# A one-layer decoder on eight cores: two kinds of early loads moved, key weights in quarters, and biases by one-hot columns

## The chip, the cores and the metric

One Trainium2 chip, one program on all 8 of its NeuronCores. Each core computes 2 of the 16 batch entries; the weights are copied to every core. The metric is the device time in microseconds of the slowest core. Engines are named as in the profile: PE (TensorE), DVE (VectorE), ACT (ScalarE), POOL (GpSimd), SP (SyncE, which here only issues DMAs).

## The reference, cut to what matters

```python
# x: (16, 56, 256), ctx: (16, 1500, 256), all fp32
x = x + attention(layernorm(x))          # 16 heads of 128, rotary, masked, biases b_Q b_K b_V
x = x + two_attentions(layernorm(x), ctx)
# inside two_attentions (h = layernorm of its input, fp8 rounding of the factors):
#   core = gqa(ln(q), ln(k), v)              over the 56 tokens, 16 query heads, 8 key heads
#   kx, vx = split(ctx @ w_kv_x.T)           1500 context rows, 8 key heads
#   xout = gqa(ln(qx), ln(kx), vx)
#   out = fp8(concat(core, xout)) @ wproj.T
t = rmsnorm(layernorm(x)) * norm_w
G = softmax of the top 4 of t @ gate_w.T + gate_b, scattered over 16 experts
h = einsum('mh,eoh->emo', t, w1) + b1[:, None, :]
act = a * sigmoid(1.702 * a) * (b + 1)       # a, b: even and odd columns of h, clipped at 7
x = layernorm(x) + einsum over experts of G * (act @ w2.T + b2)
```

## The kernel before, in words

Each core holds its 112 tokens (2 x 56) on partitions. Where fp32 accuracy is wanted from one-pass matmuls, an operand is split in two fp32r parts, `hi` (a copy rounded on ACT) and `lo` (the rest, subtracted on POOL or DVE), and three products are added: hi*hi, hi*lo, lo*hi. Each engine has its own instruction stream, and semaphores join them. The work has four phases, one after the other in each stream.

**Attention phase** (`attention_phase`). A LayerNorm of `x` gives `xn`, PE turns it (`turn_x`, L607), ACT copies it to SBUF as `xT` (L452). Twelve chunks (`project`, L621) multiply `xT` by 512 columns of the q, k and v weights `w`; the bias of chunk n is added by one more matmul (L625) of a selector `sel[:, n, :]` and the split bias rows `b_r`. `sel` is made on POOL (`sel_rows`, L507) and widened on ACT (L448). DVE makes the split bias rows. Beside it runs the first half of the context key work, `KeyUnits`: the 1500 context rows of both entries come in 12 parts of 250 rows (`context` n, SP L165), are split by `ctx_hi` (ACT L172) and `ctx_lo` (POOL L186), and 48 units (`k_project`, PE L218, six matmuls each) give 125 rows x 4 key heads. Of these only the row variances are kept: `k_square` (ACT L179), `k_sums` (DVE L205), and for each part `k_power` (POOL L197). The key weights `wk` come in two halves of 512 KB (`keys` n, SP L431) and are centred for each head (`key_centre`, DVE L545 to L547), split by `key_hi` (ACT L455) and `key_lo` (DVE L551). `keys_turn` keeps a turned copy.

**Cross phase** (`cross_phase`). Twelve more projections (L955) from fp8-rounded sources, LayerNorm for each head, the self-attention of four head groups (`score`, `exp`, `mix`, `smooth` on DVE L926, `quantise` on DVE L103 to L107), and the second half of the key units. Of the context queries only q times the key weights is made: `query` n (PE L982, L987), split by `query_hi` (ACT L843) and `query_lo` (DVE L908). The `store` steps (SP L238) write the deviation rows to DRAM, which `deviations` steps read back widened to all rows (SP L250).

**Context phase** (`context_phase`). 14 chunks of 128 query rows: `score` against the split context (PE L1385, three thirds), `soft` (DVE L1324 to L1330), `exp` (ACT L1226), `scale` (ACT L1233), `turn` (PE L1393), `hi` (ACT L1239) and `lo` (DVE L1339), and `mix` with the context rows themselves (PE L1407). These rows come in 8 parts of 375 KB (`load_C`, SP L1182) into two buffers `stageC`, which lie over the square buffers `sq` of the key units, and are split by `ctx_hi` (ACT L1272) and `ctx_lo` (POOL L1298). `again` loads the context of the second entry a second time; `projection` loads the 16 parts of `wproj`.

**Expert phase** (`expert_phase`). LayerNorm (DVE, with `rstd` by POOL L1582), turned on PE (L1645), read by ACT as `x_hi` (L1553) and `xT`. For each of 16 experts `hidden_layer(e)` does six matmuls (L1656) and a bias matmul (L1660) with `sel[:, e, :]`; then sigmoid gating on DVE and ACT, `turn` (L1666) and `output_layer` (L1673). The bias rows `b_raw` are cleared by POOL (L1577), loaded by SP (L1533, after eight weight loads), rounded on ACT (L1550), and their low part is made on POOL (L1586). In ACT's stream the wait for that load stands ahead of `x_hi`. The weights `w1` come through ten buffers and are split by `w1_upper` (ACT L127) and `w1_lower` (POOL and DVE L134).

What sets the order: the constants with names in capitals are due times in units of one projection or chunk. A function for each phase (`attention_order`, `cross_order`, `context_order`) sorts all steps by them, and each engine runs the steps that concern it in that order; `attention_loads`, `cross_loads` and `context_loads` do so for SP. So a constant changes no work, only the place of a step in the stream of its engine.

```python
    def project(self, pe, u):          # before, L208
        pe.wait_ge(k.cT_lo_done, n + 1)
        if u < UNITS_N:
            pe.wait_ge(k.wk_lo_done, half + 1)
```

Of the kernel before, what the change touches and what calls it, by code (L numbers as in the profile page):

```python
# [47 lines left out]
LO_ROW = 64  # L48
# [90 lines left out]
class KeyUnits:  # L139
# [167 lines left out]
A_VALUES = 1.6  # L307
A_CHUNK_LAGS = {"copy": 0.6, "rotate": 1.09, "rotated": 1.92, "turn": 1.62, "turn_read": 2.06}
A_HEAD_LAGS = {"score": 2.76, "mask": 3.41, "sign": 3.65, "exp": 4.8, "sum": 5.86, "weigh": 5.74, "turn_w": 5.78, "turn_w_read": 6.56, "mix": 7.35, "mix_read": 8.95, "out": 9.99, "add": 11.26}
A_UNIT_LAGS = {"k_project": 0.02, "k_square": 0.81, "k_sums": 1.67}  # L310
A_UNIT_PARTS = ((14, 0.39, 12.14), (10, 12.45, 15.89))
A_POWER_LAG = 6.02

A_CONTEXT = {"key_centre": (-5.7, -0.43), "key_hi": (-0.86, 1.43), "key_lo": (-1.71, 2.86)}
A_SCALES = 6.4
A_PART_LAGS = {"ctx_hi": -3.0, "ctx_lo": -0.18}
A_TURN_KEYS = {"keys_turn": 5.45, "keys_turn_read": 5.65}

# [48 lines left out]
def attention_phase(nc, k):  # L367
    order = attention_order()
    keys = KeyUnits(k)
    with ExitStack() as ctx:  # L370
# [27 lines left out]
        ident_done, sel_done, sel_ready, b_zeroed, b_ready = sig("ident_done"), k.sel_done, k.sel_ready, k.b_zeroed, k.b_ready  # L398
# [23 lines left out]
        def sync(sp):  # L422
            for step, n in attention_loads():
# [16 lines left out]
                if step == "context":  # L440
                    keys.load(sp, n)
# [1488 lines left out]
```

## Time and profile before

| | us |
|---|---|
| three runs | 429.26, 428.83, 416.33 |
| median of them | 428.83 |
| the profiled execution, device time | 414.97 |
| its span, slowest core (core 1) | 413.2 |
| its other cores | 404.1 to 411.7 |

The profiled execution lasts 1.8 us longer than its span, for start and end. The page of the profile counts PE busy for 89% of the span, DVE 58%, ACT 55%, POOL 36%. Rows are from core 1 where nothing else is said. In a row of the timeline the columns are: start in us from the start of the span, duration in us, engine, line, operation, output<-input, shape, how many were merged, and in brackets how long the engine had been idle before and what ended that. A row of the page's groups has the count, the group's busy time and the mean in ns of one, then the idle time before them.

### The profile page before, as it was taken

The numbers are of one execution on the slowest core, as the hardware profiler recorded it, in microseconds if no ns is written. First come the engines' busy times: TensorE is split into PE (matmuls) and PEld (weight loads), VectorE is DVE, ScalarE is ACT, GpSimd is POOL, SyncE is SP. The second block draws the span as 40 slices with busy tenths as digits, with TensorE's granted clock in tenths as the row PEclk, the third lists the DMA queues.
The fourth block names the chain that finished last, engine by engine and source line by source line (L and its number), as shares of the span: only waits on it lengthen the run. The fifth ranks groups of instructions, "written<-read, shape, count | busy, mean of one in ns | idle before, by whom it ended". The sixth has DMA issues, their size and how long they took to land.

```text
span 413.2 us, 5748 instructions; the slowest of 8 cores (404.1 to 413.2 us)
## 1 busy us (share of the span) xinstructions
PE 367.8 (89%) x1943; PEld 293.7 (71%) x1943; DVE 240.4 (58%) x556; ACT 228.5 (55%) x452; POOL 147.2 (36%) x130
## 2 busy tenths in 40 slices
PE   3599999997999999878698999999999997188997
PEld 1257676875756666666577999997999897166775
DVE  2846757552674767842464366346336575469995
ACT  2434764731858765550876567456655755275652
POOL 1343648465446636700302012001310154355640
PEclk9799999998999999899899999999999999779999
DMA  6936243611652320005599423233650039999200
GB/s 139 346 90 209 46 186 95 234 51 26 144 161 104 103 102 0 2 1 130 124 192 229 142 76 112 76 75 76 190 187 1 29 102 301 300 333 348 75 2 11
DMA packets 21132, 53.20 MB, mean 129 GB/s; under 512 B 2816, under 2 KB 7888, under 8 KB 20976
## 3 DMA queue, kind: packets, MB, share of 16 engines
q1 hardware_dynamic: 21104, 52.84, 43.5%
q8 instruction: 16, 0.26, 0.3%
q14 instruction: 12, 0.10, 0.1%
HBM read 52.62 MB, written 0.21 MB: 128 GB/s over the span
## 4 chain that ended last, share of the span: by engine, by line
PE 59%; DMA 11%; DVE 10%; ACT 8%; POOL 5%; issue 4%; SPq 2%; DVEq 0%; ACTq 0%; POOLq 0%
PE banks L218 12%; PE banks L1407 10%; PE banks L1385 10%; DMA sq<-ctx_dram 6%; PE banks L1656 5%; PE banks L1393 3%; PE banks L955 3%; PE banks L621 3%; PE banks L1673 3%; POOL krs L197 2%; DMA stageT<-ctxT_dram 2%; DMA sq<-w_dram 2%; DMA d_b_raw<-b_dram 2%; PE banks L987 1%; ACT c_P L1226 1%
## 5 line engine op out<-in xcount | busy, mean ns | idle before, releaser
L1339 DVE TENSOR_TENSOR PT_lo<-banks,PT_hi 125x512 fp32r<-125x512 f32 x42 | 27.8, 684 | 37.1 <-ACT PT_hi L1239 37.0
L1239 ACT ACTIVATE PT_hi<-banks 125x512 fp32r<-125x512 f32 x42 | 24.1, 595 | 41.0 <-PE banks L1393 41.0
L1298 POOL TENSOR_TENSOR c_c_lo<-sq,c_c_hi 125x768 fp32r<-125x768 f32 x8 | 14.7, 1842 | 87.0 <-ACT c_c_hi L1272 87.0
L1407 PE MATMUL banks<-PT_hi,c_c_hi 125*128 125x256 f32 (+1 forms) x144 | 44.3, 307 | 0.2 <-issue 0.2
L205 DVE TENSOR_REDUCE kss<-sq 125x4 f32<-125x512 f32 x48 | 32.5, 681 | 18.7 <-ACT sq L179 18.5
L1407 PE MATMUL banks<-PT_lo,c_c_hi 125*128 125x256 f32 (+1 forms) x144 | 43.3, 300 | 0.0
L1407 PE MATMUL banks<-PT_hi,c_c_lo 125*128 125x256 f32 (+1 forms) x144 | 43.3, 300 | 0.0
L179 ACT ACTIVATE sq<-banks 125x512 f32<-125x512 f32 x48 | 28.7, 598 | 22.1 <-PE banks L218 22.1
L197 POOL TENSOR_TENSOR krs<-kss,mhalf 125x16 f32<-125x16 f32 x12 | 35.5, 2962 | 1.0
L1385 PE MATMUL banks<-cT_hi,q_hi 128*128 128x500 f32 x84 | 34.5, 411 | 0.6 <-ACT rows L233 0.6
L1393 PE MATMUL banks<-ident,c_P 128*125 128x128 f32 x168 | 25.4, 286 | 9.1 <-ACT c_P L1233 8.5
L1385 PE MATMUL banks<-cT_hi,q_lo 128*128 128x500 f32 x84 | 33.0, 393 | 0.0
L1385 PE MATMUL banks<-cT_lo,q_hi 128*128 128x500 f32 x84 | 32.9, 392 | 0.0
L1393 PEld LDWEIGHTS banks<-ident,c_P 128*125 128x125 f32 x168 | 22.8, 194 | 12.7 <-ACT c_P L1233 11.3
L1233 ACT ACTIVATE c_P<-c_P,c_rsum 128x500 f32<-128x500 f32 x42 | 28.4, 705 | 3.2 <-DVE c_rsum L1334 3.2
L1324 DVE CUSTOM_DVE_ANT_0 c_P<-banks,inv_dev 128x1500 f32<-128x1500 f32 x12 | 20.6, 1720 | 13.6 <-PE banks L1385 13.6
L1407 PEld LDWEIGHTS banks<-PT_hi,c_c_hi 125*128 125x128 f32 x144 | 27.2, 189 | 0.7 <-issue 0.4
L1407 PEld LDWEIGHTS banks<-PT_lo,c_c_hi 125*128 125x128 f32 x144 | 27.3, 190 | 0.5
L1407 PEld LDWEIGHTS banks<-PT_hi,c_c_lo 125*128 125x128 f32 x144 | 27.3, 189 | 0.0
L621 PE MATMUL banks<-w,a_xT 128*112 128x512 f32 x48 | 25.9, 667 | 1.0 <-DMA w<-w_dram 1.0
L218 PE MATMUL banks<-wk_hi,PT_hi 128*125 128x512 f32 x48 | 22.6, 471 | 2.0 <-POOL PT_lo L186 2.0
L218 PE MATMUL banks<-wk_hi,cT_hi 128*125 128x512 f32 x48 | 20.4, 424 | 4.4 <-DVE wk_lo L551 4.4
(297 smaller groups left out, 922.2 us busy)
## 6 DMA issues: line engine op xcount, KB each, us to landing
w<-w_dram SPq DMA_DIRECT2D x24, 512.0 KB, 6.4
d_w_raw<-w_dram SPq DMA_DIRECT2D x8, 512.0 KB, 9.1
d_w<-w_dram SPq DMA_DIRECT2D x16, 256.0 KB, 9.7
stageT<-ctxT_dram SPq DMA_DIRECT2D x15, 250.0 KB, 7.8
sq<-ctx_dram SPq DMA_DIRECT2D x8, 375.0 KB
stageT<-proj_w_dram SPq DMA_DIRECT2D x9, 256.0 KB, 5.1
spare<-attn_wo_dram SPq DMA_DIRECT2D x4, 512.0 KB, 6.6
sq<-w_dram SPq DMA_DIRECT2D x4, 512.0 KB, 10.5
```

Of the source, the lines that this page charges most:

```text
L179: act.activation(k.sq[u % 4], k.p_keys[u % 2][0:TT_C], ACT.Square, scale=float(D) ** -0.5).then_inc(k.k_squared, 1)
L197: pool.tensor_tensor(out, sums, half, ALU.pow).then_inc(k.k_powed, 1)
L205: dve.tensor_reduce(out, k.sq[u % 4], AX_X, ALU.add).then_inc(k.k_summed, 1)
L218: ins = pe.matmul(k.p_keys[u % 2][0:TT_C].rearrange("p g e -> p (g e)"), x[:, kc, t0:t0 + TT_C], w[:, kc, half * CH:(half + 1) * CH], star ...
L621: pe.matmul(k.pj[n % 2], xT[:, kc, :], k.w[n % NW][:, kc, :], start=kc == 0, stop=False)
L1233: act.mul(at, at, rsum[:, i % 4:i % 4 + 1]).then_inc(scaled, 1)
L1239: act.activation(k.PT_hi[0:TT_C, SLOT_OF[i], 4 * r:4 * r + 4, :], turned_at(i, r), ACT.Copy).then_inc(PT_hi_done, 1)
L1339: dve.tensor_tensor(k.PT_lo[0:TT_C, at[0], at[1], :], turned_at(i, r), k.PT_hi[0:TT_C, at[0], at[1], :].bitcast(F32), ALU.subtract).then_i ...
L1385: ins = pe.matmul(scores(i)[:, t, :], x[:, kc, b, m * QR:(m + 1) * QR], c[:, kc, :], start=n == 0, stop=n == len(terms) - 1)
L1393: ins = pe.transpose(turned_at(i, r)[:, a, :], P[i % 2][:, j * TT_C:(j + 1) * TT_C], k.ident[:])
L1407: ins = pe.matmul(mixed_at(n, kc), c[:, j, kc * 128:(kc + 1) * 128], p[0:TT_C, slots(n), j, :], start=j == 0 and t == 0, stop=j == NT_C - ...
L1656: pe.matmul(ph[e % NPH][:], x[:, kc, :], w[e % R1][:, kc, :], start=n == 0, stop=False)
```

## The change

1. The two halves of the key weights and context part 0 are issued by ACT at the head of its stream, ahead of everything, and no longer by SP.
2. Key weights are centred and split by quarters (one of the two contraction blocks of one half) instead of halves. The first unit of each half waits for each operand just ahead of the matmul that reads it.
3. The first two loads of context rows are issued by SP in the cross phase, ahead of the second `store` step, once all `k_sums` are done; the context phase starts with part 2.
4. Bias matmuls of both phases take a one-hot column `k.hot[:, e:e+1]`, widened by a stride of zero, on 48 partitions instead of the selectors `sel`. POOL's clearing and selector step and ACT's widening step go. In the expert phase the bias rows are loaded first of all (three loads of 16 rows); ACT rounds them and `upper(EARLY)` follows ahead of the wait for the turned `x`; POOL makes their low part ahead of `rstd`. The bias matmul is the first of an expert instead of the last, and those of the first four experts stand between the turning of `x` and the first hidden layer.
5. The due times are others. Sorted, they move these steps: ACT runs `ctx_hi` 0 ahead of `turn_x`, and `ctx_hi` 1 ahead of `copy` 0; DVE runs `sum` 3 of the attention two `k_sums` earlier; DVE runs `smooth` 3 ahead of `quantise` 2, which now stands between `query_lo` 0 and 1, with `quantise` 3 between `query_lo` 2 and 3; `store` 0 stands ahead of `context` 9; in the context phase SP loads `again` 0 first and `projection` 0 and 1 after the last `deviations`. POOL's order in the context phase is the same, PE's nearly.

```diff
@@ KeyUnits.project
-        pe.wait_ge(k.cT_lo_done, n + 1)
-        if u < UNITS_N:
-            pe.wait_ge(k.wk_lo_done, half + 1)
+        first_of_half = u < UNITS_N and tile == 0
+        if not first_of_half:
+            pe.wait_ge(k.cT_lo_done, n + 1)
@@
+            if first_of_half:
+                pe.wait_ge(k.wk_lo_done if w is k.wk_lo else k.wk_hi_done, KC * half + kc + 1)
+                pe.wait_ge(k.cT_lo_done if x is lo else k.cT_hi_done, n + 1)
@@ attention_phase, scalar
-            act.wait_ge(sel_done, 1)
-            act.activation(sel, sel_rows[:].unsqueeze(2).to_broadcast([T2, NA, T2]), ACT.Copy).then_inc(sel_ready, 1)
+            act.dma_start(wk_half(wk_raw, 0), wk_half(k.d_ctx_wk, 0)).then_inc(wk_loaded[0], 16)
+            keys.load(act, 0)
+            act.dma_start(wk_half(wk_raw, 1), wk_half(k.d_ctx_wk, 1)).then_inc(wk_loaded[1], 16)
@@ attention_phase, tensor
-                    pe.matmul(k.pj[n % 2], sel[:, n, :], b_r, start=False, stop=True).then_inc(k.projected, 1)
+                    pe.matmul(k.pj[n % 2], k.hot[:, n:n + 1].to_broadcast([HOT, T2]), b_r, start=False, stop=True).then_inc(k.projected, 1)
@@ due times, some of them
-A_HEAD_LAGS = {"score": 2.76, "mask": 3.41, "sign": 3.65, "exp": 4.8, "sum": 5.86, "weigh": 5.74, "turn_w": 5.78, "turn_w_read": 6.56, "mix": 7.35, "mix_read": 8.95, "out": 9.99, "add": 11.26}
+A_HEAD_LAGS = {"score": 2.65, "mask": 3.92, "sign": 3.67, "exp": 4.82, "sum": 5.43, "weigh": 5.74, "turn_w": 5.78, "turn_w_read": 6.51, "mix": 7.48, "mix_read": 8.81, "out": 10.17, "add": 11.26}
-A_PART_LAGS = {"ctx_hi": -3.0, "ctx_lo": -0.18}
+A_PART_LAGS = {"ctx_hi": -3.76, "ctx_lo": 0.16}
...
-C_CONTEXT_LOADS = (-0.4, 0.08, 0.13, 2.09, 4.24, 5.83, 8.0, 9.9)
+C_CONTEXT_LOADS = (-0.15, 1.73, 2.94, 6.03, 8.06, 10.27)
@@ cross_phase, sync
                 if step == "store":
+                    if n == B - 1:
+                        sp.wait_ge(k.k_summed, NU)
+                        for p in range(2):
+                            sp.dma_start(k.stageC[p], k.d_ctx[0, :, PC * p:PC * (p + 1), :]).then_inc(k.c_loaded[p], 16)
                     keys.store_rows(sp, n)
@@ expert_phase, sync
             sp.wait_ge(k.mixed, MIX_STEPS * len(GROUPS))
+            for row in (0, E, LO_ROW):
+                sp.dma_start(b_raw[row:row + E, :], k.d_b1).then_inc(b_loaded, 16)
             load_w1(sp, k, EARLY)
@@
-                    sp.wait_ge(b_zeroed, 2)
-                    for row in (0, LO_ROW):
-                        sp.dma_start(b_raw[row:row + E, :], k.d_b1).then_inc(b_loaded, 16)
@@ expert_phase, scalar
-            act.wait_ge(sel_done, 2)
-            act.activation(sel[:], sel_rows[:].unsqueeze(2).to_broadcast([128, E, T2]), ACT.Copy).then_inc(sel_ready, 1)
-            act.wait_ge(b_loaded, 64)
+            act.wait_ge(b_loaded, 32 + 48)
             act.activation(b_r[:], b_raw[:], ACT.Copy).then_inc(b_copied, 1)
+            upper(EARLY)
             act.wait_ge(x_turned, 3)
@@ expert_phase, gpsimd
-            pool.wait_ge(k.out_done, len(GROUPS))
-            pool.memset(b_raw[:], 0.0).then_inc(b_zeroed, 1)
-            pool.wait_ge(k.projected_out, 1)
-            pool.tensor_tensor(sel_rows[:], k.ident[:, 0:E], k.ident[:, LO_ROW:LO_ROW + E], ALU.add).then_inc(sel_done, 1)
+            pool.wait_ge(b_copied, 1)
+            pool.wait_ge(k.w1_lo_done[0], EARLY)
+            pool.tensor_tensor(b_r[LO_ROW:], b_raw[LO_ROW:], b_r[LO_ROW:].bitcast(F32), ALU.subtract).then_inc(b_ready, 1)
+            pool.wait_ge(b_ready, 2)
             pool.wait_ge(k.ln_var, 3)
             pool.tensor_tensor(rstd[:], ve[:], k.mhalf[0:T2, 0:2], ALU.pow).then_inc(k.ln_rstd, 1)
@@ expert_phase, tensor
+            def hidden_bias(e):
+                pe.matmul(ph[e % NPH][:], k.hot[:, e:e + 1].to_broadcast([HOT, T2]), b_r[:], start=True, stop=False)
...
+            pe.wait_ge(b_ready, 2)
+            for e in range(NPH):
+                hidden_bias(e)
             pe.wait_ge(x_hi_done, KC)
             hidden_layer(0)
```

## Rows read from the trace of the kernel before

**Rows 1.** Page of the profile: span, granted clock in 40 slices, one group

```profile
span 413.2 us, 5748 instructions; the slowest of 8 cores (404.1 to 413.2 us)
...
PEclk9799999998999999899899999999999999779999
...
L205 DVE TENSOR_REDUCE kss<-sq 125x4 f32<-125x512 f32 x48 | 32.5, 681 | 18.7 <-ACT sq L179 18.5
```

**Rows 2.** Spans and granted clocks of the cores, core 2

```profile
core 2: 411.7 us, clock 0.963
```

**Rows 3.** Timeline of the start

```profile
2.60 0.68 SPq L431 DMA_DIRECT2D spare<-ctx_wk_dram  x1
...
6.09 0.36 ACT L452 ACTIVATE a_xT<-banks 128x224 f32<-128x224 f32 x1 [2.33 <-PE banks L607]
...
7.04 3.73 PE L621 MATMUL banks<-w,a_xT 128*112 128x512 f32 x4 [0.99 <-DMA w<-w_dram]
...
10.32 1.22 DVE L545 TENSOR_REDUCE a_w_mean<-spare 128x8 f32<-128x1024 f32 x1 [1.85 <-DMA spare<-ctx_wk_dram]
...
12.51 0.62 ACT L172 ACTIVATE cT_hi<-stageT 128x500 fp32r<-128x500 f32 x1 [6.06 <-DMA stageT<-ctxT_dram]
...
15.59 0.76 PE L218 MATMUL banks<-wk_hi,cT_hi 128*125 128x512 f32 x1 [4.40 <-DVE wk_lo L551]
...
18.28 3.38 PE L621 MATMUL banks<-w,a_xT 128*112 128x512 f32 x4
...
23.52 1.88 PE L621 MATMUL banks<-w,a_xT 128*112 128x512 f32 x4
```

**Rows 4.** Timeline of the seam between attention and cross phase

```profile
86.51 0.93 POOL L527 TENSOR_TENSOR sc<-sc,sm 112x448 f32<-112x448 f32 x1 [9.73 <-DVE sm L592]
...
94.26 2.93 POOL L197 TENSOR_TENSOR krs<-kss,mhalf 125x16 f32<-125x16 f32 x1
...
98.37 0.50 PE L218 MATMUL banks<-wk_hi,PT_hi 128*125 128x512 f32 x1 [2.00 <-POOL PT_lo L186]
...
99.90 0.63 PE L218 MATMUL banks<-wk_hi,PT_hi 128*125 128x512 f32 x1
...
100.33 0.63 PE L218 MATMUL banks<-wk_lo,PT_hi 128*125 128x512 f32 x1
```

**Rows 5.** Timeline, where the first context query waits

```profile
170.65 0.58 PE L982 MATMUL banks<-vec,spare 128*128 128x1 f32 x4 [1.94 <-DVE b_y L926]
```

**Rows 6.** Timeline of the start of the context phase

```profile
187.15 11.84 SPq L1182 DMA_DIRECT2D sq<-ctx_dram  x3
...
192.53 0.21 DVE L1330 TENSOR_SCALAR c_ebias<-qb,c_mx 128x1 f32<-128x1 f32 x1
...
195.90 0.84 ACT L1272 ACTIVATE c_c_hi<-sq 125x768 fp32r<-125x768 f32 x1 [10.10 <-DMA sq<-ctx_dram]
...
199.26 2.07 PE L1393 MATMUL banks<-ident,c_P 128*125 128x128 f32 x8 [4.82 <-ACT c_P L1233]
...
226.05 0.70 PE L1393 MATMUL banks<-ident,c_P 128*125 128x128 f32 x4 [1.45 <-ACT c_P L1233]
```

**Rows 7.** Timeline of core 2, PE, same stage

```profile
199.90 2.07 PE L1393 MATMUL banks<-ident,c_P 128*125 128x128 f32 x8 [5.33 <-ACT c_P L1233]
```

**Rows 8.** Timeline of the start of the expert phase

```profile
354.33 0.72 POOL L1582 TENSOR_TENSOR d_rstd<-d_ve,mhalf 112x2 f32<-112x2 f32 x1
...
355.81 0.64 PE L1645 MATMUL banks<-ident,d_xn 112*128 112x112 f32 x2 [3.33 <-DVEq L295]
...
361.54 0.63 ACT L1550 ACTIVATE d_b_r<-d_b_raw 128x512 fp32r<-128x512 f32 x1 [5.43 <-DMA d_b_raw<-b_dram]
...
362.31 1.28 POOL L1586 TENSOR_TENSOR d_b_r<-d_b_raw,d_b_r 64x512 fp32r<-64x512 f32 x1 [7.26 <-ACT d_b_r L1550]
...
362.71 1.19 PE L1656 MATMUL banks<-q_hi,d_x_hi 128*112 128x512 f32 x2 [6.27 <-ACT d_x_hi L1553]
```

**Rows 9.** Timeline of core 2, PE, same stage

```profile
360.88 1.19 PE L1656 MATMUL banks<-q_hi,d_x_hi 128*112 128x512 f32 x2 [4.19 <-ACT d_x_hi L1553]
```

More of the change, by code:

```diff
@@ L429, in sync @@
                         sp.dma_start(b_raw[row:row + NA, :], k.d_attn_b).then_inc(b_loaded, 16)
-                if step == "keys":
-                    sp.dma_start(wk_half(wk_raw, n), wk_half(k.d_ctx_wk, n)).then_inc(wk_loaded[n], 16)
                 if step == "tables":
@@ L439, in sync @@
                     load_weights(sp, k, n)
-                if step == "context":
+                if step == "context" and n > 0:
                     keys.load(sp, n)
@@ L668, in attention_phase @@
         return Phase(sync, scalar, gpsimd, vector, tensor)
[L671 to L687 removed]
+X_VALUES = 1.42
+X_SOURCE_LAGS = {"source": -6.69, "source_q": -2.91, "source_s": -0.76}
+X_CHUNK_LAGS = {"stats": 0.22, "power": 0.6, "apply": 1.51, "turn": 1.93, "turn_read": 2.34}
+X_HEAD_LAGS = {"score": 2.12, "greatest": 2.67, "exp": 2.92, "sum": 2.78, "weigh": 3.44, "turn_w": 3.19, "turn_w_read": 3.86, "mix": 4.71, "smooth": 4.84, "quantise": 6.81}
+X_QUERY_LAGS = {"stats": 0.54, "power": 0.84, "apply": 1.58, "turn": 2.68, "turn_read": 2.98}
+X_SPLIT_LAGS = {"query": 3.62, "query_hi": 3.63, "query_lo": 3.64}
+X_UNIT_LAGS = {"k_project": -0.07, "k_square": 0.87, "k_sums": 1.76}
+X_UNIT_PARTS = ((8, -12.1, -1.75), (16, -1.66, 10.44))
+X_POWER_LAG = 6.06
+X_PART_LAGS = {"ctx_hi": -2.32, "ctx_lo": -1.96}
+X_WEIGHT_LEAD = 8.7
+X_PART_LOADS = (-16.32, -8.46, -3.71)
+X_DEVIATION_LOADS = (-13.91, -9.85)
+X_STORES = (-16.81, 22.08)
+X_TURN = -8.57
 X_ROWS_AT = (-NX, 5 * NX)
@@ L1034 @@
 NPC = NT_C // PC
-C_SCORE = (-0.2, 0.0, 0.06)
-C_TURN = (0.94, 1.11, 1.28)
-C_HI = (0.87, 1.08, 1.22)
-C_LO = (0.87, 1.12, 1.16)
-C_CHUNK_LAGS = {"soft": -0.05, "exp": 0.61, "sum": 0.53}
-C_SCALE = (0.62, 0.69, 0.94)
+C_SCORE = (-0.27, 0.0, 0.07)
+C_TURN = (0.92, 1.11, 1.16)
+C_HI = (0.88, 1.17, 1.22)
+C_LO = (0.9, 1.12, 1.16)
+C_CHUNK_LAGS = {"soft": 0.09, "exp": 0.61, "sum": 0.53}
+C_SCALE = (0.76, 0.8, 0.94)
 C_LATE = (0.62, 0.62, 0.23)
@@ L1078, in context_loads @@
     steps = [(i - C_DEVIATION_LEAD, "deviations", i) for i in range(2, NCHUNK)] + [(C_WV, "values", 0)]
-    for name, times in (("context", C_CONTEXT_LOADS), ("again", C_AGAIN_LOADS), ("projection", spread(*C_PROJECT_LOADS))):
-        steps += [(time, name, n) for n, time in enumerate(times)]
+    for name, times, first in (("context", C_CONTEXT_LOADS, 2), ("again", C_AGAIN_LOADS, 0), ("projection", spread(*C_PROJECT_LOADS), 0)):
+        steps += [(time, name, first + n) for n, time in enumerate(times)]
     return in_order(steps)
@@ L1655, in hidden_layer @@
                         pe.wait_ge(x_ready, 1)
-                    pe.matmul(ph[e % NPH][:], x[:, kc, :], w[e % R1][:, kc, :], start=n == 0, stop=False)
-                if e == 0:
-                    pe.wait_ge(b_ready, 2)
-                    pe.wait_ge(sel_ready, 2)
-                pe.matmul(ph[e % NPH][:], sel[:, e, :], b_r[:], start=False, stop=True).then_inc(hidden, 1)
+                    ins = pe.matmul(ph[e % NPH][:], x[:, kc, :], w[e % R1][:, kc, :], start=False, stop=n == len(terms) - 1)
+                ins.then_inc(hidden, 1)
             def turn(e):
@@ L1750, in decoder_layer @@
         k.rsm = sb(whole, "rsm", [128, 2 * NH])
+        k.hot = sb(whole, "hot", [HOT, E], F32R)
         k.mhalf = sb(whole, "mhalf", [128, 2 * G])
```

110 lines of the change are left out of this document (46 added, 64 removed).

## The prediction

> **What bounds the kernel now.** I read the page first. The span is 413.2 us, and PE is granted full clock in most of its slices; the low ones are the second, two in the middle and two near the end [rows 1]. Since PE is busy in 89% of the span, time can be won only where PE stands still, and after a standstill it runs at the lower clock level for a while. So the next views are the timelines around PE's idle times, in order of time. There are five, and the reader is to see in each which engine ended the wait.
>
> Start. PE's first projection is over at 10.8, then PE stands 4.40 us for `wk_lo` and begins the first key unit at 15.59 [rows 3]. Behind that stand late loads: key weights at 10.32, context part 0 at 12.51. And PE is slow again: the second projection takes 3.38 us, the third 1.88, the same four matmuls at 1.2 and at 2.4 GHz.
>
> Seam of attention and cross phase. PE waits 2.00 us for the low part of context part 6, which POOL reaches only after three `k_power` of 2.93 us in a row, and these began late because POOL had idled 9.73 us for DVE's sum. After the wait PE runs at the lower clock: starts 0.43 us apart at 99.90 and 100.33 [rows 4].
>
> Queries. PE waits 1.94 us for DVE L926, `smooth` 3 [rows 5].
>
> Start of the context phase. ACT waits 10.10 us for the context rows that SP issued at 187.15, splits them at 195.90, and only then can do `exp` 0, whose bias was ready at 192.74. PE waits 4.82 us for it on core 1, and once more 1.45 us at 226.05 for a late part [rows 6]; on core 2 the first of these waits is 5.33 us [rows 7].
>
> Start of the expert phase. PE turns `x` at 355.81 and waits 6.27 us for `x_hi`. ACT stands in the wait for the bias rows until 361.54 [rows 8]. On core 2 the wait is 4.19 us [rows 9].
>
> In between PE has no idle rows of weight, so each of these waits moves the end by nearly its size. The metric is the slowest core, and core 2 (411.7, [rows 2]) is so near to core 1 that the expert wait, which is smaller there, has to be counted on it.
>
> **The change part by part.** The sum is made on core 2, with the rows of core 1 where the stage is alike on both.
>
> Start, by ACT's loads. `keys` 0 was issued at 2.60 [rows 3]; ACT can issue it at its first moment, some 1.8 us earlier, beside SP's `x` and `w`. The bytes to be moved ahead of the first unit stay the same, and so do the DMA engines. What is new in ACT's stream is that `ctx_hi` 0 stands ahead of the copy of `xT`. So the first projection starts no earlier than the landing of part 0 plus 0.62 and 0.36 and the hops between, some 1.2 us. Were the landing still 12.51, the projection would start at 13.7, run at the lower clock for its 3.7 us, and be followed without a pause by unit 0 (1.4), the second projection at full clock (1.9) and unit 1: this would begin near 21, where it begins now after 18.28 + 3.38. That is a gain of 0 to 0.5, and the lower end is -1, because `copy` 0 now stands behind `ctx_hi` 1. If the 1.8 us of earlier issue come through to part 0 (an estimate: a landing at 10.7 or a little before), the projection starts near 11.5 and the gain is 2.5 to 3. The other end is a landing at the time of `w` (7.04), worth 5. I take 2.5. The quarters cost nothing: `key_lo` of both quarters is due some 2 us after `xT`, and PE is then still in its first projection of 3.7 us. Without that cover they would cost what DVE's extra small operations take, under 1 us. The selectors' removal frees POOL and ACT where both are idle, and the one-hot matmul streams the same 512 columns: 0 both.
>
> By the Trainium skill (Trainium Kernel Development and Optimization, the notes on DMAs from SP, ACT and POOL), DMAs issued by several engines run on the same 16 DMA engines and interleave, and this saves only the issue time. By that rule the start is worth the 1.8 us of earlier issue at most, and the sum would be 401.2. The trace of before has one queue alone and can't tell.
>
> Seam. `sum` 3 goes two `k_sums` forward, 0.681 us each [rows 1], and the waits between them. POOL was idle for it, so all its chain comes forward, by 1.4 at least. PE's wait is 2.00 and can't give more. What is late next is ACT's split of part 6 and PE's own `out` 3, which both end about when the wait would. I take 2.0, and 1.0 for the slow clock behind it (eight or so matmuls at 0.43 apart, which cost near 0.2 each more than at full clock): 3.0, bounds 1.0 and 3.6. `context` 9 now waits for `store` 0, some 3 us later; its cover is that ACT used it 10 us after its issue.
>
> Queries. `smooth` 3 no longer waits for a quantisation, worth up to 1.94. The quantisation then stands between the first two `query_lo`, and the next between the third and the fourth, on which PE's queries wait. I take 1.0, bounds 0 and 2.
>
> Context phase. Parts 0 and 1 are issued when the last square is summed, more than 10 us before their use, with the DMA engines free. So ACT splits part 0 at once, and `exp` 0 starts at 192.8 instead of 196.7: 3.9 on core 1, which leaves 0.9 of the 4.82 [rows 6]. With the same 0.9 left, core 2 gains 4.4 of 5.33 [rows 7]. The slow clock after the wait (eight transposes in 2.07 us) gives 0.6. Next late could be `soft` 1 or its deviations; these loads come forward too, as SP no longer waits for a buffer before them. The third wait, 1.45 at 226.05, was a part stuck behind other loads; core 2 doesn't have it, so it counts only for core 1. Core 2: 5.0, bounds 3 and 6. The wait for all sums that SP gets holds up only `store` 1 behind it, which is due later anyway. The two projection loads that move behind `deviations` 13 have 20 us until their split: 0.
>
> Expert phase. The bias rows come first, so ACT's wait ends before `x` is turned, and the split of w1 2 fits in ahead of it. But POOL makes the bias's low part (1.28) ahead of `rstd`, where it had two small steps: `rstd` comes 0.7 later than 354.33. Then four bias matmuls at the lower clock, 0.43 each, stand between the turning and the first hidden layer: turning 0.64, bias 1.7, and DVE's low part of w1 0 ends about then. So on both cores the first hidden layer starts near 3.0 after the turning starts. Core 1: 355.81 + 0.7 + 3.0 = 359.5 for 362.71. Core 2: turning began 0.64 before 360.88 - 4.19 = 356.69, at 356.05; plus 3.7 is 359.75 for 360.88. The bias matmul that left the first layer gives 0.4 more. Core 1 gains 3.6, core 2 1.5; bounds 0 and 3.6. From there on PE is full, and all cores take the same time.
>
> **The sum.** Core 2: 2.5 + 3.0 + 1.0 + 5.0 + 1.5 = 13.0, so 398.7. Core 1: 2.5 + 3.0 + 1.0 + (3.9 + 0.6 + 1.45) + 3.6 = 16.1, so 397.1. Slowest 398.7, plus 1.8 outside the span: 400.5, against 414.97 of the profiled execution. That execution lies near the lowest run shown (416.33), not near the median (428.83); two of the three runs are 3% above it, and the sum says nothing of what made them so.
>
> **The rivals.**
>
> The DMA engines bound the start (0.18). For it: in the start they are the ones that release DVE and ACT both times [rows 3]. Against it: early bytes were held back by the order of one queue. The gain of 2.5 becomes 0, or 403.0.
>
> By the Trainium skill (DMA: Bandwidth & Descriptors, Queues, rings and completion order), each DMA engine takes turns between the queues at packet granularity, so neither queue is put off entirely; by it part 0 would land between the two ends taken above. No row of before shows two queues.
>
> The new places in the streams replace the waits that they remove, at the seam and in the queries (0.12). For it: both gains come from one step that passes others on DVE. Against it: POOL's 9.73 idle. The gains 3.0 and 1.0 go, and 404.5 is left.
>
> The bias rows still come late (0.08). They are queued behind two w1 loads of 512 KB. If they land as late as 358, the low part and now also `rstd` wait, and the first layer starts near 365 instead of 359.75: 405.7. Landing before 353.5 it costs nothing. Against it: ahead of them there is now a third of what was there before.
>
> Two or three of these at once (0.13): 409.
>
> Slower than before (0.04): the lower clock spreads. Place: context phase, where PE would be full for more than 100 us. Price: half of each microsecond at 1.2 GHz (3.38 against 1.88). From 29 us of it on all 14.5 are gone, from 46 us the kernel is slower by 2%, 423. For it speak only the runs 3% above; against it that this stage is at full clock now.
>
> That ACT's loads are not issued early is excluded by their place, ahead of any wait.
>
> **How the numbers follow.** Forecast 0.45. A measurement of this kernel tells about 2% from no change, here 8.3 us, so 406.7 is the limit. Faster by over 2%: forecast 0.45, start 0.18, streams 0.09 of 0.12, late bias 0.03 of 0.08: 0.75. Within 2%: 0.03 + 0.05 + 0.13 = 0.21. Slower 0.04. The low end is all terms near their upper bounds, 5.5 below: 395. The upper end takes in the rivals to 409 and a run that stands above the profiled one as those of before do, 3% on 400.5, or 413: I set 414.
>
> **What would show it.** First key unit right behind the first projection, at full clock, and unit 1 at 19; the wait before L218 at the seam gone or under 0.5; no wait of 1.9 before L982; ACT L1272 not waiting for a DMA at the context start and PE's wait there near 1; `d_b_r` before the turning and the first L1656 3 us after it. Wrong would be a first projection later than 13, a bias rounding after 354, or waits of more than 3 us at new places of the cross phase.

## The result: 0.9% faster, where 3.5% was forecast

| | us |
|---|---|
| before, median of 12 runs (lowest) | 421.94 (411.74) |
| after, median of 12 runs (lowest) | 410.00 (408.94) |
| after / before | 0.9908, 95% interval 0.9884 to 0.9931 |
| profiled execution of after (before) | 410.05 (414.97) |
| its span on the slowest core (before) | 408.2 (413.2) |

The profiled execution became 4.9 us shorter instead of 14.5. The 0.9% is clear of the noise of the runs but far smaller than forecast; the time lies inside the range given, near its upper end. The median of before is raised by executions in which the cores of one die ran at a lower clock; the ratio compares only executions without that. First the page of after, three lines:

```profile
span 408.2 us, 5763 instructions; the slowest of 8 cores (406.0 to 408.2 us)
...
PEclk9999999999999999998999999999999999589999
...
q10 hardware_dynamic: 816, 1.30, 1.6%
```

The granted clock is full almost everywhere, the low slices of the middle are gone and two near the end are left [rows 1], the cores lie within 2.2 us of each other where they lay within 9, and there is a second DMA queue with 1.30 MB, ACT's. So most of what the waits cost went. The time did not follow, and the timelines of after, in the order of the prediction, say where. The start, core 1:

```profile
1.42 0.60 ACTq L165 DMA_DIRECT2D stageT<-ctxT_dram  x1
...
11.81 0.42 DVE L542 CAST q_lo<-a_b_raw 48x512 fp32r<-48x512 f32 x1 [5.66 <-DMA a_b_raw<-attn_b_dram]
...
12.66 0.62 ACT L172 ACTIVATE cT_hi<-stageT 128x500 fp32r<-128x500 f32 x1 [8.73 <-DMA stageT<-ctxT_dram]
13.19 0.34 ACT L456 ACTIVATE a_xT<-banks 128x224 f32<-128x224 f32 x1
...
13.58 3.75 PE L625 MATMUL banks<-w,a_xT 128*112 128x512 f32 x4 [6.62 <-ACT a_xT L456]
...
17.77 0.50 PE L221 MATMUL banks<-wk_hi,cT_hi 128*125 128x512 f32 x1
...
19.26 1.88 PE L625 MATMUL banks<-w,a_xT 128*112 128x512 f32 x4
```

Context part 0 is issued 2.5 us earlier and lands when it did before (12.66 for 12.51). The small bias rows, for which DVE waits, land at 11.8 for 7.3; the row of before, core 1:

```profile
7.32 0.43 DVE L538 CAST q_lo<-a_b_raw 112x512 fp32r<-112x512 f32 x1 [2.08 <-DMA a_b_raw<-attn_b_dram]
```

The first projection runs at 13.58, later than the 13 that the prediction named as the sign of its being wrong; behind it the clock is full (second projection 1.88 us for 3.38). The seam, core 1:

```profile
88.11 0.93 POOL L531 TENSOR_TENSOR sc<-sc,sm 112x448 f32<-112x448 f32 x1 [6.08 <-DVE sm L596]
...
98.25 1.98 PE L660 MATMUL banks<-spare,a_zT 128*112 128x256 f32 x8 [0.63 <-ACT a_zT L492]
99.99 0.49 PE L221 MATMUL banks<-wk_hi,PT_hi 128*125 128x512 f32 x1
```

No wait stands in front of the last line, where 2.00 us stood [rows 4], and none of 1.94 us in front of the queries [rows 5], which core 1 of after begins at 169.06. But 99.99 is later than the 98.37 of before, as the attention phase ahead of it had become longer. The start of the context phase and of the expert phase, core 2:

```profile
167.59 1.73 SPq L789 DMA_DIRECT2D sq<-ctx_dram  x2
...
181.65 0.83 ACT L1280 ACTIVATE c_c_hi<-sq 125x768 fp32r<-125x768 f32 x1
...
192.93 1.30 PE L1401 MATMUL banks<-ident,c_P 128*125 128x128 f32 x8 [0.94 <-ACT c_P L1241]
...
346.59 0.70 POOL L1585 TENSOR_TENSOR d_rstd<-d_ve,mhalf 112x2 f32<-112x2 f32 x1 [0.50 <-DVEq L295]
347.37 1.26 POOL L134 TENSOR_TENSOR q_lo<-w_raw_late,q_hi 128x512 fp32r<-128x512 f32 x1
...
347.52 1.26 DVE L276 TENSOR_SCALAR d_xn<-x,d_rstd,d_shift 112x256 f32<-112x256 f32 x1
...
348.89 0.64 PE L1644 MATMUL banks<-ident,d_xn 112*128 112x112 f32 x2 [4.09 <-DVEq L298]
...
351.44 1.20 PE L1660 MATMUL banks<-q_hi,d_x_hi 128*112 128x512 f32 x2
```

The first two loads of rows are issued 14 us before ACT splits them, ACT doesn't wait for them, and PE's wait is 0.94 for 5.33 [rows 7]; the first expert layer stands 2.55 us behind the turning, for 4.8 before [rows 9]. By 351.44 core 2 is 9.4 us ahead of its 360.88. At its last output layer it is 5.7 ahead (401.30 for 406.98): nearly four are lost where nothing seemed to change, in the experts. Here is one expert of the kernel before, timeline of core 1, PE:

```profile
380.52 0.39 PE L1660 MATMUL banks<-d_b_r,d_sel 128*112 128x512 f32 x1
380.76 0.36 PE L1666 MATMUL banks<-ident,d_act_f 112*128 112x112 f32 x2
380.95 1.03 PE L1673 MATMUL banks<-d_w,d_aT 128*112 128x256 f32 x4
381.63 0.81 PE L1656 MATMUL banks<-PT_hi,d_x_hi 128*112 128x512 f32 x2
...
383.21 0.39 PE L1660 MATMUL banks<-d_b_r,d_sel 128*112 128x512 f32 x1
```

And one of after, the same view:

```profile
378.03 1.03 PE L1674 MATMUL banks<-d_w,d_aT 128*112 128x256 f32 x4
378.99 0.48 PE L1648 MATMUL banks<-d_b_r,hot 48*112 48x512 f32 x1
379.39 0.72 PE L1660 MATMUL banks<-q_hi,d_x_hi 128*112 128x512 f32 x2
...
382.04 0.48 PE L1648 MATMUL banks<-d_b_r,hot 48*112 48x512 f32 x1
```

No idle time is printed in either, yet an expert takes 2.69 us before (380.52 to 383.21) and 3.05 after (378.99 to 382.04). The bias matmul is behind it: the matmuls of L1673 are followed 0.68 us after their start, those of L1674 only after 0.96, and the bias matmul itself by the next after 0.40 for 0.24. The weight loads of after say why (engine PEld, same stretch):

```profile
378.99 0.17 PEld L1648 LDWEIGHTS banks<-d_b_r,hot 48*112 48x112 f32 x1 [0.34 <-issue]
379.39 0.27 PEld L1660 LDWEIGHTS banks<-q_hi,d_x_hi 128*112 128x112 f32 x2 [0.24 <-issue]
```

Each begins in the same moment as its matmul, after a gap, while other loads run ahead under the matmul before. The same is seen at L629 in the attention phase: projection, bias and key unit take 3.71 us for 3.34. So it is 0.37 us for each of 12 matmuls there and 0.36 for each of 16 in the experts, 10.2 us in all.

The table sums up all cores: means of eight cores in the one profile of each kernel, each stage from the start of the first (or last) row of a line to that of the next. The last three columns are experiments, below.

| stage (us) | before | after | after_rows112 | before_rows48 | before_ctx_early |
|---|---|---|---|---|---|
| first key unit starts at | 14.9 | 16.7 | 16.7 | 15.5 | 15.5 |
| to the last attention score (L637, after L641) | 57.2 | 59.4 | 57.0 | 60.0 | 57.4 |
| to key unit 24 (the wait of the seam is in it) | 24.9 | 22.7 | 22.7 | 24.9 | 24.9 |
| to the first cross projection | 17.5 | 15.7 | 15.7 | 17.1 | 17.1 |
| to the first score (with the queries) | 69.3 | 67.3 | 67.4 | 70.2 | 70.6 |
| to the first mix (context start) | 28.9 | 25.1 | 24.7 | 28.4 | 24.0 |
| to the last mix | 126.9 | 126.6 | 126.6 | 127.0 | 126.6 |
| to the first hidden layer | 18.4 | 17.8 | 17.1 | 18.8 | 18.1 |
| to the last output layer | 46.2 | 50.8 | 45.1 | 50.9 | 46.1 |
| sum | 404.2 | 402.2 | 392.8 | 412.8 | 400.2 |

### The profile page after: what moved, and what is told of

Read it like the earlier page. It is cut to its first block, busy times and chain, and to the rows that moved or that the text cites. A ratio compares the mean times of both kernels' runs of the same rounds, so it can differ in the third digit from the quotient of the medians.

```text
span 408.2 us, 5763 instructions; the slowest of 8 cores (406.0 to 408.2 us)
## 1 busy us (share of the span) xinstructions
PE 373.0 (91%) x1943; PEld 289.5 (71%) x1943; DVE 246.6 (60%) x564; ACT 226.5 (55%) x452; POOL 142.1 (35%) x128
## 4 chain that ended last, share of the span: by engine, by line
PE 66%; DVE 15%; ACT 6%; DMA 6%; issue 3%; POOL 2%; SPq 1%; DVEq 0%; POOLq 0%; ACTq 0%
PE banks L1415 13%; PE banks L221 11%; PE banks L1393 11%; PE banks L1660 6%; PE banks L1401 4%; PE banks L625 3%; PE banks L963 3%; PE banks L1674 3%; DMA a_b_raw<-attn_b_dram 2%; DMA sq<-w_dram 2%; DMA w<-w_dram 2%; PE banks L660 2%; PE banks L1648 2%; ACT c_P L1234 2%; DVE c_P L1332 1%
## 5 line engine op out<-in xcount | busy, mean ns | idle before, releaser
L1306 POOL TENSOR_TENSOR c_c_lo<-sq,c_c_hi 125x768 fp32r<-125x768 f32 x8 | 14.9, 1864 | 78.3 <-ACT c_c_hi L1280 78.3
L205 DVE TENSOR_REDUCE kss<-sq 125x4 f32<-125x512 f32 x48 | 32.4, 681 | 14.5 <-ACT sq L179 14.3
L625 PE MATMUL banks<-w,a_xT 128*112 128x512 f32 x48 | 24.4, 632 | 6.7 <-ACT a_xT L456 6.5
L1234 ACT ACTIVATE c_P<-c_P,c_ebias 128x1500 f32<-128x1500 f32 x14 | 21.7, 1550 | 13.7 <-DVE c_ebias L1338 13.7
L1401 PE MATMUL banks<-ident,c_P 128*125 128x128 f32 x168 | 24.2, 278 | 4.6 <-ACT c_P L1241 3.4
L963 PE MATMUL banks<-w,b_xq 128*112 128x512 f32 x48 | 22.6, 594 | 0.7 <-ACT tok L831 0.7
```

The costliest lines, as they stand in the source:

```text
L205: dve.tensor_reduce(out, k.sq[u % 4], AX_X, ALU.add).then_inc(k.k_summed, 1)
L625: pe.matmul(k.pj[n % 2], xT[:, kc, :], k.w[n % NW][:, kc, :], start=kc == 0, stop=False)
L963: ins = pe.matmul(k.pj[n % 2], xq[:, X_SOURCE[kind], kc, :], k.w[(NA + n) % NW][:, kc, :], start=kc == 0, stop=kc == KC - 1)
L1234: act.activation(P[i % 2][:], P[i % 2][:], ACT.Exp, scale=SCALE, bias=ebias[:, i % 2:i % 2 + 1], accum_out=esum[:, i % 4:i % 4 + 1]).then_ ...
L1401: ins = pe.transpose(turned_at(i, r)[:, a, :], P[i % 2][:, j * TT_C:(j + 1) * TT_C], k.ident[:])
```

## The experiments

Twelve kernels ran, each beside the kernel before on the same chip; ratios are to that. Where kernels that were measured on different chips are compared, it is by these ratios and by stages.

### What the bias matmul costs

Theory A: the few partitions. Rival B: the stride of zero. Rival C: the new place. `after_rows112` pads the operands of the changed kernel; the added rows of the one-hot column are zero:

```diff
-LO_ROW, HOT = 32, 48
+LO_ROW, HOT = 32, 112
@@ expert_phase, sync
-            for row in (0, E, LO_ROW):
+            for row in range(0, HOT, E):
```

> The changed kernel with the bias operands on 112 partitions instead of 48, the one-hot column still widened by a stride of zero. In the traces, a projection with its bias and a key unit takes 3.71 us in the changed kernel and 3.34 before, and an expert 3.05 us for 2.69; that is 0.37 for each of 28 bias matmuls, 10.2 us. Theory A, that the small number of partitions costs it (the weight load of such a matmul starts only when the matmul before it has ended, and so does the one behind it): all 0.37 go, an expert takes 2.69 us and the kernel is about 10 us faster than the changed one, near 400. Theory B, that the stride of zero costs it: nothing changes, an expert stays at 3.05 us. Theory C, that the new place of the bias matmul as the first of its group costs it: nothing changes in the experts, and as the attention phase has kept the old place, its 3.71 would be unexplained.

Measured: 402.98 us (median), ratio 0.9706 (0.9654 to 0.9758). Core 1, PE; an expert takes 2.70 us, and L1674 is followed after 0.67:

```profile
381.78 1.03 PE L1674 MATMUL banks<-d_w,d_aT 128*112 128x256 f32 x4
382.45 0.59 PE L1648 MATMUL banks<-d_b_r,hot 112*112 112x512 f32 x1
...
385.15 0.58 PE L1648 MATMUL banks<-d_b_r,hot 112*112 112x512 f32 x1
```

The one-hot column with its stride of zero, and its place, are still there; B and C fall. In the table the sum is 9.3 us below that of after. The other way round, `before_rows48` takes nothing of the change but the number of rows:

```diff
-LO_ROW = 64
+LO_ROW = 32
@@ both phases, tensor
-                    pe.matmul(k.pj[n % 2], sel[:, n, :], b_r,
+                    pe.matmul(k.pj[n % 2], sel[0:48, n, :], b_r[0:48],
-                pe.matmul(ph[e % NPH][:], sel[:, e, :], b_r[:],
+                pe.matmul(ph[e % NPH][:], sel[0:48, e, :], b_r[0:48],
```

> The kernel before with one thing of the change: both bias matmuls read 48 partitions of the same dense selectors and bias rows (low part in rows 32 to 47). No stride of zero, no other order, same loads. Theory A: each of 28 bias matmuls costs 0.37 more, an expert 3.05 us for 2.69, a projection with bias and unit 3.7 for 3.34; 8 to 10 us slower than before, since a part of the 12 in the attention phase may be hidden by waits. Theory B and C: no change.

Measured: 423.77 us, ratio 1.0194 (1.0129 to 1.0259), 8.6 us more in the table. Core 1, PE:

```profile
393.99 0.62 PE L1656 MATMUL banks<-q_hi,d_x_lo 128*112 128x512 f32 x2
394.55 0.48 PE L1660 MATMUL banks<-d_b_r,d_sel 48*112 48x512 f32 x1
394.95 0.41 PE L1666 MATMUL banks<-ident,d_act_f 112*128 112x112 f32 x2
...
397.55 0.48 PE L1660 MATMUL banks<-d_b_r,d_sel 48*112 48x512 f32 x1
```

An expert takes 3.00 us. Of the 4.1 us that eleven such matmuls could cost between the first key unit and the last score of the attention phase, 2.7 show (60.0 for 57.2). PE's idle time in that stage fell from 0.7 us to nothing, so half of the rest went into waits that were there; the other 0.7 is not explained. Two sizes between tell where the step lies.

> The changed kernel with the bias operands on 64 partitions. It asks where the step lies. If the cost is one of half the array (64 rows or fewer), this is as slow as the changed kernel: an expert at 3.05 us, total within 1 us of it. If the cost falls with each row that is used, an expert comes to some 2.97 us (a fourth of the way from 48 rows to 112) and the total is 2.5 us less.

> The changed kernel with bias operands on 80 partitions. 48 and 64 rows both took 3.05 us an expert, 112 and 128 took 2.69. If the cost is one of half the array, 80 rows is as fast as 112: 2.69 us an expert and a total near that of after_rows112. If it falls with rows, it lies between.

Measured with 64 rows: 411.01 us, ratio 0.9924 (0.9887 to 0.9962); with 80: 401.97 us, ratio 0.9725 (0.9680 to 0.9770). Core 1, PE, with 64 rows:

```profile
382.74 0.48 PE L1648 MATMUL banks<-d_b_r,hot 64*112 64x512 f32 x1
...
385.79 0.48 PE L1648 MATMUL banks<-d_b_r,hot 64*112 64x512 f32 x1
```

And with 80:

```profile
382.51 0.59 PE L1648 MATMUL banks<-d_b_r,hot 80*112 80x512 f32 x1
...
385.20 0.58 PE L1648 MATMUL banks<-d_b_r,hot 80*112 80x512 f32 x1
```

3.05 us and 2.69. It is no slope but a step, somewhere between 64 and 80 rows. So a matmul on 48 or 64 rows among matmuls on 112 and 128 costs 0.36 to 0.37 us here. With 64 rows its weight load and the next one have the gaps of 0.34 and 0.25 us again, with 80 rows they have none: the loads stop running ahead, as they would if the array had to be empty before such a matmul and again behind it. The Trainium skill (TensorEngine Tiling (Array Packing), Tiling Modes, Key Properties) has the rule: "Changing tiling mode (not just tile) drains the TensorE", with modes of 128, 64 and 32 rows. The step and the gaps agree with it, if a matmul on at most 64 rows falls into a mode of its own, which no run here shows directly; by it the price of 28 such matmuls stood to be asked for ahead of the run.

### The context loads alone

`before_ctx_early` is the kernel before with part 3 of the change.

> The kernel before with one part of the change: the first two loads of context rows are issued in the cross phase ahead of the second store, once all sums are done. My theory: the wait of 4.8 to 5.3 us ahead of the first L1393 falls to about 1, and the whole comes down by 4 to 5 us, plus up to 1.4 on cores with the later wait. Rival, another wait takes its place (deviations, which now stand behind 750 KB on the same queue): ACT's wait for the rows goes, but PE's first turning comes less than 2 us earlier.

Measured: 409.05 us, ratio 0.9854 (0.9802 to 0.9907), so 1.5% of the time, or 6 us. Core 2, PE:

```profile
195.75 1.30 PE L1397 MATMUL banks<-ident,c_P 128*125 128x128 f32 x8 [0.97 <-ACT c_P L1237]
```

The wait ahead of the first turning of `c_P` is 0.97 us for 5.33, on all eight cores, and the stage from first score to first mix falls from 28.9 to 24.0. No other wait took its place; the stage ahead of it is 1.2 us longer, by a lower clock on some cores (see below, at the queries). This part alone brought as much as the whole change, or more.

### The start

`r112_sp_issues` gives the three early loads back to SP at their due places (those lines are left out here); everything else is `after_rows112`.

```diff
@@ attention_phase, scalar
-            act.dma_start(wk_half(wk_raw, 0), wk_half(k.d_ctx_wk, 0)).then_inc(wk_loaded[0], 16)
-            keys.load(act, 0)
-            act.dma_start(wk_half(wk_raw, 1), wk_half(k.d_ctx_wk, 1)).then_inc(wk_loaded[1], 16)
```

> The changed kernel with bias operands on 112 rows (after_rows112), and the two halves of the key weights and context part 0 issued by SP at their due places again instead of by ACT. In the changed kernel part 0 is issued 2.5 us earlier than before and lands at the same 12.5 to 12.7, and the small bias rows land at 11.8 for 7.3. Theory, two queues share the same engines: here the bias rows land near 7.3 again and DVE's first L549 runs at about 10.3, while part 0 lands near 12.5; the first projection stays near 13.5 and the whole within 1 us of after_rows112. Rival, the second queue hides issue time: part 0 lands later than 13.5 here and the kernel is over 1 us slower than after_rows112.

Measured: 402.78 us, ratio 0.9668 (0.9613 to 0.9722), not to be told from after_rows112. Core 0:

```profile
6.82 0.43 DVE L541 CAST q_lo<-a_b_raw 112x512 fp32r<-112x512 f32 x1 [1.28 <-DMA a_b_raw<-attn_b_dram]
...
10.11 0.69 DVE L548 TENSOR_REDUCE a_w_mean<-spare 128x4 f32<-128x512 f32 x1 [2.14 <-DMA spare<-ctx_wk_dram]
```

Bias rows and key weights land at 6.8 and 10.1 again; ACT has part 0 at 12.02. The mean over the cores of ACT's first split is 11.6 us in the kernel before and 11.6 in the one after; that of the bias rows is 6.8 and 10.7. In the changed kernel the second queue made nothing land sooner that was needed, and made the small load of the first queue late, and `w` too: its first load lands at 9.8 in the mean of the cores for 6.3 before. At the last score of the attention phase this kernel is 1.6 us ahead of after_rows112 in the mean of the cores (72.0 for 73.6). But three kernels below with the same start as after_rows112 come there at 72.7 to 73.0, so that 0.7 to 1.6 is all that can be said; in the total it is inside the intervals. In `r112_turn_bias_first`, ACT copies `xT` before it splits part 0, and SP loads the bias rows first of its weights.

> after_rows112 with ACT's copy of xT ahead of the split of part 0, and SP's bias rows issued ahead of the first projection weights. If the wait of PE until 13 (for ACT, which stands before part 0) costs time, the first projection starts at 7 to 8 and the first key unit by 15, so that all later work is 2 us earlier. If what bounds the start is the landing of part 0 and key weights, the first key unit stays near 17, runs after a pause at the lower clock, the second projection takes 3.4 us for 1.9, and the kernel is 1 to 2 us slower than after_rows112.

Measured: 402.09 us, ratio 0.9668 (0.9619 to 0.9718). Core 1, PE:

```profile
10.63 0.62 ACT L172 ACTIVATE cT_hi<-stageT 128x500 fp32r<-128x500 f32 x1 [3.90 <-DMA stageT<-ctxT_dram]
...
13.53 3.72 PE L625 MATMUL banks<-w,a_xT 128*112 128x512 f32 x4 [7.20 <-DMA w<-w_dram]
```

Neither expectation was right. ACT's copy ran at 6.37, and PE still stood until 13.53, now for the projection weights `w`. They were there by 7.04 with one queue [rows 3], and at 10.4 to 13.5 with two, over the cores of this kernel, where SP issues them behind the bias rows. In the changed kernel, where SP issues them first, they land at 7.5 to 10.6. So with another order of ACT alone its first projection could have begun near 9.8 in the mean instead of 12.5, but not near 7: bytes of key weights went ahead of bytes of `w`. And the second queue can bring what it carries early: part 0 is split here at 9.4 in the mean of the cores, for 11.6, and the first key weights land at 7.7 for 9.7; `w` pays for it. What is moved in all differs little: by 10 us from the start the DMA engines of a core had moved 1.6 MB in the mean before and after, and 1.7 MB here. The first key unit comes 0.9 us earlier here than in after_rows112 on average (15.7), the last attention score 1.5 (72.1); against the three kernels with the same start it is 0.5 and 0.6 to 0.9.

### Seam and queries

`r112_dve_due_back` has three due times of before in `after_rows112`; PE's, ACT's and POOL's orders stay.

```diff
-"exp": 4.82, "sum": 5.43,
+"exp": 4.82, "sum": 5.86,
@@ cross phase
-"smooth": 4.84, "quantise": 6.81
+"smooth": 4.97, "quantise": 5.89
```

> after_rows112 with three due times of before (sum, smooth, quantise), which changes the order on DVE alone: the attention's sums stand behind one or two more k_sums again, smooth 3 behind the quantisation of the group before. If the seam and query gains come from these places, the stretch from the last projection of the attention phase to the first of the cross phase grows from 46.1 to 48.4 us (as before the change), the one from there to the first context query from 53.4 to 54.8, and the total by 3 to 4 us. If they come from POOL's free time or the early loads instead, both stretches stay.

Measured: 404.17 us, ratio 0.9751 (0.9688 to 0.9814). In the total, where 3 to 4 us were expected, that is 0.5% above after_rows112, and the intervals overlap. The queries lose 1.2 us (53.4 to 54.5), near the 1.4 expected. The seam loses 0.6 where 2.3 were expected; core 1, PE:

```profile
97.15 0.50 PE L221 MATMUL banks<-wk_hi,PT_hi 128*125 128x512 f32 x1 [0.33 <-POOL PT_lo L186]
```

The expectation took a wrong landmark (the last projection, which the new due times have moved past an `out` of 1.7 us) and a wrong distance: `sum` 3 stands behind one `k_sums` again here, and behind two in the kernel before. The second one of before had its own wait in front of it, on DVE of core 1:

```profile
84.14 0.69 DVE L205 TENSOR_REDUCE kss<-sq 125x4 f32<-125x512 f32 x1 [0.99 <-ACT sq L179]
```

0.99 + 0.69 for it and 0.6 for the other are 2.3, and from the last attention `out` to key unit 24 all kernels of before have 3.98 us, those with the new due times 1.74, this one 2.32. So the run shows 0.6 us of the seam's gain to be the place of `sum` 3, as predicted; the other 1.7 is read from the rows of before and not shown by a run of its own. The lower clock behind the wait (17.5 us to the first cross projection for 15.7) did not come back with a wait of 0.33.

### POOL's order at the start of the expert phase

`r112_rstd_first` puts POOL's `rstd` ahead of the low part of the bias rows; `r112_pool_holds` lets POOL wait, after `rstd`, for DVE's normalised `x`.

> after_rows112 with POOL's rstd of the expert LayerNorm ahead of the low part of the bias rows, as before the change. In after_rows112 on core 2 rstd starts at 344.99 where DVE was ready at 343.5, and DVE's L276 beside POOL takes 1.26 us for 0.41. Theory: the turning of x comes about 1.3 us earlier and the first hidden layer as much, unless the low part (now later) holds up the first bias matmuls; total 0.5 to 1.3 us less. Rival, the low part was not what rstd waited for: no change of the 5.4 us that PE idles ahead of L1644.

> after_rows112 with POOL waiting, after rstd, until DVE has normalised x, before it starts the low part of w1 2. It asks why DVE's L276 takes 1.26 us there and 0.41 before the change. Theory, DVE's TENSOR_SCALAR doesn't run while POOL reads and writes SBUF: L276 takes 0.41, and x is turned 0.85 us earlier. Rival, DVE is slow for another reason (memory traffic of the weight loads): L276 stays above 1 us.

Measured: 404.2 us, ratio 0.9723 (0.9667 to 0.9780), and 402.12 us, ratio 0.9678 (0.9642 to 0.9715). Neither is to be told from after_rows112 in the total. Core 2 of `r112_pool_holds`:

```profile
344.86 0.41 DVE L276 TENSOR_SCALAR d_xn<-x,d_rstd,d_shift 112x256 f32<-112x256 f32 x1
...
345.46 1.27 POOL L134 TENSOR_TENSOR q_lo<-w_raw_late,q_hi 128x512 fp32r<-128x512 f32 x1 [0.83 <-POOL d_rstd L1585]
345.61 1.27 DVE L276 TENSOR_SCALAR d_xh<-x,d_rstd,d_shift 112x256 f32<-112x256 f32 x1
```

The theory on L276 holds: 0.41 us with POOL waiting, 1.27 for the next of the same shape, which starts 0.15 behind POOL's instruction and ends 0.15 behind it. All eight cores show the pair, and from L276 to the turning it is 0.5 us for 1.3. On core 5 of after_rows112 DVE starts first, 0.11 ahead of POOL: its L276 keeps its 0.41 us, and POOL's instruction takes 1.43 for 1.26. The time is only moved, as `xh` and what DVE has behind it are late instead: from turning to first hidden layer it is 2.8 us for 2.2. With `rstd` first the way from the last mix to the turning shrinks by 0.3 us on average, and PE then waits 0.55 us for DVE's low part of w1; nothing is won.

### Together

`r112_one_queue_best` has 112 rows, loads by SP alone, `xT` copied first, `rstd` first; `r112_two_queue_best` is `r112_turn_bias_first` with `rstd` first.

> after_rows112 with the early loads issued by SP alone, ACT's copy of xT ahead of the split of part 0, and rstd ahead of the low part of the bias rows. By my reading of the start, the first projection begins near 7 (w lands there with one queue, at 11 to 13 with two), the first key unit follows the landing of part 0 near 15, and the attention phase ends as early as in r112_sp_issues or up to 1 us earlier; with 0.8 us from rstd the total is 1 to 2 us under after_rows112. Against it: the pause before the first unit brings back the lower clock, worth 1.5 us.

> r112_turn_bias_first with rstd ahead of the low part of the bias rows: its start (last attention projection on average 1.5 us earlier than in after_rows112) and 0.8 us from rstd; 1 to 2 us under after_rows112, near 400.

Measured: 400.09 us, ratio 0.9688 (0.9611 to 0.9765), and 401.51 us, ratio 0.9708 (0.9651 to 0.9765). Core 2 of the first, PE:

```profile
6.15 3.60 PE L624 MATMUL banks<-w,a_xT 128*112 128x512 f32 x4 [0.45 <-ACT a_xT L455]
...
13.79 0.79 PE L221 MATMUL banks<-wk_hi,cT_hi 128*125 128x512 f32 x1 [3.81 <-ACT wk_hi L458]
...
17.34 3.05 PE L624 MATMUL banks<-w,a_xT 128*112 128x512 f32 x4
```

The first key unit starts at 13.4 on average for 16.7, and 1.2 of the 3.3 us are gone by the last attention score (58.2 us for 57.0): behind the pause of 3.81 us the clock is the lower one (second projection 3.05 us for 1.88). The spans are 394.9 to 396.9 us for 395.3 to 399.4. Against both kernels every version with more than 64 rows is ahead; among themselves the intervals overlap.

## Why the prediction was wrong, point by point

**The step that failed** is the sentence that costs the bias matmuls: "the one-hot matmul streams the same 512 columns: 0 both". It counted columns and not rows. The cost is 0.36 to 0.37 us for each of 28 matmuls, 10.2 us, of which 9.3 show in the mean of the cores. Forecast and result are 9.6 us apart. The range of bounds gave this term no width at all. With 112 rows and all else left as it was, core 2 comes 12.3 us earlier to its last output layer (394.69 for 406.98), where 13.0 had been summed up. That the two are so near is partly chance: the other terms miss in both directions.

**Start**: forecast 2.5 us gained, bounds -1 to 5. With 112 rows the last attention score of core 2 comes 1.2 us later (74.6 for 73.5), in the mean of the cores 1.5. The four kernels with this start and 112 rows lie at 72.7 to 73.6 in that mean, the two with the start of before at 72.1 and 72.8: the start gained nothing, and how much it lost is open. The first rival, that the DMA engines bound the start, is what the runs show, with a turn that it did not have: `w` and the bias rows fell back. The rule cited from the Trainium skill (Trainium Kernel Development and Optimization, Key Constraints: issuing from several engines saves issue time alone) gave 1.8 at most and was nearer than the estimate taken, and still too high. The rule of the Trainium skill on turns between the queues (DMA: Bandwidth & Descriptors, Queues, rings and completion order) put part 0 between 7.04 and 12.51; in the mean it landed at 11.6 as before, and at 9.4 where SP issued `w` later; what the trace shows of that rule besides is the first queue's small load waiting beside the other's large ones.

**Seam**: forecast 3.0 (2.0 for the wait, 1.0 for the clock), measured 4.0 on core 2: 2.2 for the wait and 1.8 for the clock (17.5 to 15.7 us). The mechanism was right, and the clock's term too small by its own working: eight matmuls at near 0.2 each make 1.6, and 1.0 was taken. On core 2 of before nine start 0.43 apart, which makes the 1.8; the granted clock over the 70 matmuls behind the wait is 0.90 before and 1.00 after. The place of `sum` 3 is shown by a run for 0.6 of the 2.2 alone.

**Queries**: forecast 1.0 within 0 to 2. From the first cross projection to the first query core 2 gains 1.4, and another 1.5 from there to the first score. The second was not in the sum: it is clock. The windows view has a line for each stretch: the window, its length, the busy time of PE, PEld, DVE, ACT and POOL with their counts, then PEclk, the DMA share and GB/s. Core 0 of before:

```profile
169.00:182.00 13.00, 11.41 (x72) 9.96 (x72) 8.29 (x23) 7.58 (x15) 5.88 (x5) 1.00 0.01 2
```

Core 2 of before:

```profile
170.70:185.00 14.30, 12.75 (x72) 11.29 (x72) 8.15 (x23) 7.47 (x15) 5.68 (x5) 0.88 0.01 2
```

Core 3 of `before_ctx_early`:

```profile
170.00:187.00 17.00, 15.80 (x72) 14.29 (x72) 8.13 (x23) 7.82 (x15) 5.66 (x5) 0.70 0.13 47
```

The same 72 matmuls behind the same wait of 1.94 us, and windows of 13.0, 14.3 or 17.0 us that hold them. In `before_ctx_early` two of the eight cores took 18.2 us from query to first score, and which core it hits is not settled by anything here. A standstill of PE is a risk beside its own length; without the wait every core of after takes 13.98 us from query to score.

**Context phase**: forecast 5.0 on core 2, bounds 3 to 6; measured 4.9 from first score to first mix (30.31 to 25.46), and by the part alone. On core 1 the late part at 226.05 went as well, 1.7 us.

**Expert phase**: forecast 1.5 on core 2 and 3.6 on core 1 up to the first hidden layer; measured 0.5 and 1.8 (from the last mix). The bias rows are in time, as said (first hidden 2.55 us behind the turning, forecast 3.0), and the rival "late bias rows" did not come. The turning is later by two things that were not in the sum: DVE's L276 beside POOL (1.26 for 0.41), and, on core 2, the last low part of the projection weights on DVE, 1.78 us for 0.68, also beside POOL. The second is less sure: it takes 1.8 on two of the eight cores before and on six after. `rstd` itself did not wait for the low part on core 2.

**The slower side**, a lower clock that spreads, did not come; the clock is better than before.

## What to carry to other kernels

A small matmul is not cheap for having few rows: among full ones, one on 48 or 64 rows cost 0.37 us more than one on 80 or 112, so pad the contraction with zeros, and ask of each matmul whose shape is changed what its weight load does to the neighbours. A second queue did not move more bytes in the first 10 us; it changed which came first, and so a small load that everything waits for can come late beside the large ones of both. No total here tells the orders of the first loads apart. Take PE's waits away first: each may cost twice, by its length and by the clock behind it.

## What was not expected of the hardware

The 0.37 us of a short bias matmul show nowhere as idle time of PE and hardly in its busy time; only the distance between starts and the weight loads' rows give them away. A TENSOR_SCALAR of 0.41 us on DVE takes 1.26 when POOL's TENSOR_TENSOR of 1.26 has started just ahead of it, and ends with it. The Trainium skill (SBUF — State Buffer, SBUF: two separate sides) calls the port pair of DVE and GpSimd "an exclusive lock, not a bandwidth split"; the rows of L276 agree, on all eight cores of `r112_pool_holds`, and on core 5 of after_rows112, where DVE came first, it is POOL's instruction that is longer.
